# A four-layer graph network on one core: one table read for two purposes in a quarter of the edge units, and a norm placed beside products

### Which function is being tuned?

```python
# layer 2: attention over edges src -> dst
Q, K, V = enh @ Wq + bq, enh @ Wk + bk, enh @ Wv + bv       # 4 heads x 64
scores = einsum(Q[dst], K[src] + 0.2 * rel_w[edge_type]) / 8
w = softmax over the edges of one dst (scores)
agg = segment_sum(w * V[src], dst)
y = agg @ Wo + bo + h
x = x + (y - mean(y)) / sqrt(var(y) + 1e-5) * gamma + beta
# layer 3, for each of 4 heads
h = relu(layernorm(x))
feats = relu(h @ W1 + b1) @ W2 + b2                        # 64 per head
hid = relu(concat(feats[row], feats[col], elem) @ A1 + ab1) # 129 per head
w = exp(leaky_relu(hid @ A2 + ab2) - max)
x = x + segment_sum(w * feats[col], row) / segment_sum(w, row)
```

### What was edited?

1. Layer 2's scores: of each round's four units, three are gathered and spilled as before. The fourth (ALONE) gathers only the key half, 1 KB a row, into a tile of its own, and is not spilled. Its index is made by VectorE as 2n.
2. Layer 2's values: three units of a round are loaded from `v_edges`; GpSimd gathers the fourth from the value half of `tab_kv` (index 2n + 1).
3. Layer 2's norm moves into layer 3's node phase. Both norms are taken for 5 nodes at a time; the first group's before the products, those of group g + 1 while TensorE works on group g. ScalarE takes the square roots between its other work. The loops of VectorE and ScalarE over the groups are written out.
4. Layer 3 stores two tables: `tab_both` (774 columns: 516 as `tab_dst`, 256 of features, 2 of zeros) through SyncE, `tab_dst` (516) through GpSimd's queue. The staging tile has two halves.
5. Layer 3's scores: the fourth unit (BOTH) gathers `tab_both`, whose features ride along and are spilled by SyncE to `feats_edges`.
6. Layer 3's pooling: three units of a round are gathered, from the third part of `tab_both`'s rows (258 columns); the fourth is loaded by SyncE from `feats_edges`. ScalarE weights one tile of each unit, VectorE the other, as layer 2 did, and the accumulator's two additions stand around the weighting.

```diff
 layer_2_scores
-            gather_rows(pool, b["tab_kv"], c["other"][:, 1], lambda k, j: rows[:, k, j, :], got, keys_ready, spilled=spilled)
+            for u in range(NU):
+                k = u % RING
+                if u >= RING:
+                    pool.wait_ge(keys_ready, u + 1 - RING)
+                    if k != ALONE:
+                        pool.wait_ge(spilled[k], u // RING * 16)
+                for j in range(UT):
...
+                    if k == ALONE:
+                        pool.indirect_dma_start(rows_alone[:, j, :], None, b["tab_kv"].rearrange("n (k d) -> (n k) d", k=2), ...)
+                    else: ...
 layer_2_values
+            for u in range(ALONE, NU, RING):
+                if u >= RING:
+                    pool.wait_ge(weighted_ready, u + 1 - RING)
+                    pool.wait_ge(weighted_1, u + 1 - RING)
+                for j in range(UT):
+                    pool.indirect_dma_start(rows[:, ALONE, j, :], ... b["v_at"] ...)
...
-            center(step, h[:], None, moments, stats, var_ready)
-            for n in range(NB):
-                last = dve.scalar_tensor_tensor(h[:, n, :], h[:, n, :], stats[:, 0, n:n + 1], gamma[:], ALU.subtract, ALU.mult)
...
 layer_3_nodes
+            norm(0)
+            fill(0)
...
+            for g in range(groups):
                 for j in range(TG):
                     dve.wait_ge(turned, at(g, TG, j + 1))
...
+                if g + 1 < groups:
+                    norm(g + 1)
+                    fill(g + 1)
                 for hd in range(H):
...
 (ScalarE)
                     last.then_inc(hidden_ready, 1)
+                    if hd < 2 and g + 1 < groups:
+                        spread(g + 1, hd)
                     take_feats(g, hd)
 layer_3_scores
+            def spill(i):
+                sp.wait_ge(got[BOTH], at(i, 16 * UT, 16 * UT))
+                sp.dma_start(b["feats_edges"][:, bass.ds(i * UT, UT), :], rows_both[:, :, HA:HA + D]).then_inc(spilled, 16)
 layer_3_pool
+            def load(i):
+                wait_for(sp, weighted_ready, at(i, RING, 0))
+                wait_for(sp, weighted_1, at(i, RING, 0))
+                sp.dma_start(rows[:, BOTH, :, 0:D], b["feats_edges"][:, bass.ds(i * UT, UT), :]).then_inc(got[BOTH], 16)
...
-            gather_rows(pool, b["tab_feats"], c["other"][:, 0], lambda k, j: rows[:, k, j, :], got, weighted_ready)
+            for u in range(NU):
+                k = u % RING
+                if k == BOTH:
+                    continue
...
-                    for j in range(UT):
-                        last = dve.tensor_tensor(weighted[:, k, j, 0:D]...
+                    dve.tensor_tensor(weighted[:, k, 0, 0:D]...
```

More of the change, by code:

```diff
@@ L30 @@
 RING = 4
+ALONE = RING - 1
+BOTH = RING - 1
+FW = HA // 2
+assert 2 * FW == HA and D <= FW
 TILES = (E + NB * 127) // 128
@@ L1053, in spill @@
             def spill(i):
-                for k in range(RING):
+                for k in range(ALONE):
                     sp.wait_ge(got[k], at(i, 16 * UT, 16 * UT))
@@ L1513, in _ @@
         def _(sp):
+            sp.dma_start(gamma[:], bcast_rows(t["L2_gnn_gamma"], NR)).then_inc(gamma_loaded, 16)
             for hd in range(H):
@@ L1556, in body @@
                     last.then_inc(hidden_ready, 1)
+                    if hd < 2 and g + 1 < groups:
+                        spread(g + 1, hd)
                     take_feats(g, hd)
-            each_round(act, groups, body)
+            for g in range(groups):
+                body(g)
         @block.tensor
@@ L1610, in _, with moments_of, turn_over, norm @@
             step(dve.memset(b_rows[:], 0.0))
-            center(step, x[:], None, moments, stats, var_ready)
-            dve.wait_ge(std_ready, 1)
-            step(dve.reciprocal(stats[:, 2, :], stats[:, 2, :]))
+            dve.memset(both_out[:, :, :, HA + D:3 * FW], 0.0)
+            dve.tensor_scalar(b["feats_at"][:], c["other"][:, 0], 3.0, 2.0, ALU.mult, ALU.add)
+            dve.wait_ge(gamma_loaded, 16)
+            def moments_of(of, which, nodes):
+                for n in nodes:
+                    last = dve.bn_stats(moments[:, which, n, 0:6], of[:, n, :])
+                step(last)
+                for n in nodes:
+                    last = dve.bn_aggr(moments[:, which, n, 6:8], moments[:, which, n, 0:6])
+                step(last)
+                part = slice(nodes[0], nodes[-1] + 1)
+                dve.tensor_scalar(scales[:, which, part], moments[:, which, part, 7], 1e-5, None, ALU.add).then_inc(var_ready, 1)
+                return part
+            def turn_over(g, which, part):
+                dve.wait_ge(std_ready, 2 * g + which + 1)
+                step(dve.reciprocal(scales[:, which, part], scales[:, which, part]))
+            def norm(g):
+                nodes = range(g * TG, (g + 1) * TG)
+                part = moments_of(h, 0, nodes)
+                for n in nodes:
+                    last = dve.scalar_tensor_tensor(h[:, n, :], h[:, n, :], moments[:, 0, n, 6:7], gamma[:], ALU.subtract, ALU.mult)
+                step(last)
+                turn_over(g, 0, part)
+                for n in nodes:
+                    last = dve.scalar_tensor_tensor(x[:, n, :], h[:, n, :], scales[:, 0, n:n + 1], x[:, n, :], ALU.mult, ALU.add)
+                step(last)
+                moments_of(x, 1, nodes)
+                turn_over(g, 1, part)
+            def fill(g):
+                for j in range(TG):
+                    n = g * TG + j
+                    wait_for(dve, turned, at(g, TG, 0))
+                    dve.tensor_scalar(slots[:, j, :], x[:, n, :], moments[:, 1, n, 6:7], scales[:, 1, n:n + 1],
+                                      ALU.subtract, ALU.mult).then_inc(filled, 1)
+            norm(0)
+            fill(0)
             dve.wait_ge(edge_row_loaded, 16 * H)
@@ L1617, in _ @@
             dve.tensor_copy(b2[:], ps[0:HD, 7, 2 * H:3 * H]).then_inc(bias_ready, 1)
-            def body(g):
-                for j in range(TG):
-                    wait_for(dve, turned, at(g, TG, 0))
-                    n = g * TG + j
-                    dve.tensor_scalar(slots[:, j, :], x[:, bass.ds(n, 1), :].rearrange("p o d -> p (o d)"), stats[:, 0, bass.ds(n, 1)],
-                                      stats[:, 2, bass.ds(n, 1)], ALU.subtract, ALU.mult).then_inc(filled, 1)
+            for g in range(groups):
                 for j in range(TG):
@@ L1807, in body @@
                     act.copy(weighted[:, k, :, D:D + H], score[:, bass.ds((i * RING + k) * UT, UT), :]).then_inc(weights_ready, 1)
+                    unit_got(act, i, k)
+                    for hd in range(H):
+                        part = slice(hd * HD, (hd + 1) * HD)
+                        last = act.activation(weighted[:, k, 1, part], rows[:, k, 1, part], ACT.Copy,
+                                              scale=score[:, bass.ds((i * RING + k) * UT + 1, 1), hd])
+                    last.then_inc(weighted_1, 1)
             each_round(act, NIT, body)
```

180 lines of the change are left out of this document (117 added, 63 removed).

### Where does the old version spend its time?

One profiled execution on the slowest core, in us unless ns is written; L12 is line 12 of the kernel. 1 busy time (PEld: TensorE's weight loads), 2 busy tenths in 40 slices (PEclk: granted clock), 3 DMA queues, 4 the chain that ended last, 5 costly groups with the idle time before them and its releaser, 6 DMA issues. The chain is left out here.

```text
span 4408.2 us, 75423 instructions
## 1 busy us (share of the span) xinstructions
PE 2824.2 (64%) x12873; PEld 1894.8 (43%) x12874; DVE 3088.0 (70%) x8645; ACT 1917.8 (44%) x8960; POOL 2518.9 (57%) x2429
## 2 busy tenths in 40 slices
PE   0310666566667546988984777488677777566664
PEld 0210444333334434666662444355455655343342
DVE  7886444455556745877877888722599999877776
ACT  2000444477774003555553666021499999300000
POOL 1787777377777776666660000000377777577774
PEclk9955555699999877999997999798899999766665
DMA  1111000233333116888883555000366666333333
GB/s 66 31 17 21 26 1 2 77 105 105 105 105 65 28 48 181 277 270 268 271 272 96 155 154 154 25 35 36 108 184 184 184 184 184 96 104 104 103 103 92
DMA packets 251029, 509.73 MB, mean 116 GB/s; under 512 B 63426, under 2 KB 134569, under 8 KB 249974
## 3 DMA queue, kind: packets, MB, share of 16 engines
q0 software_dynamic: 136224, 351.69, 29.2%
q1 hardware_dynamic: 114580, 154.28, 11.2%
q10 hardware_dynamic: 170, 3.20, 0.2%
HBM read 422.43 MB, written 86.51 MB: 115 GB/s over the span
## 5 line engine op out<-in xcount | busy, mean ns | idle before, releaser
L181 POOL DMA_INDIRECT l3b_rows<-tab_dst,edge_others x440 | 497.1, 1130 | 947.7 <-SPq L106 814.0
L246 POOL DMA_INDIRECT rec_src<-front_src_sorted,front_src_place x416 | 466.6, 1122 | 210.5 <-issue 130.4
L181 POOL DMA_INDIRECT l2a_rows<-tab_kv,edge_others x440 | 418.3, 951 | 229.7 <-issue 111.4
L1690 ACT ACTIVATE l3b_hid<-l3b_hid 128x129 f32<-128x129 f32 x1760 | 519.9, 297 | 36.7 <-DVE l3b_hid L1751 31.5
L1715 PE MATMUL l3b_ps<-l_hid_src,l3b_sel_turned 126*128 x1760 | 443.0, 394 | 141.4 <-DVE l3b_hid L1745 141.3
L181 POOL DMA_INDIRECT l_rows<-tab_h,edge_others x440 | 416.3, 946 | 188.6 <-issue 132.2
L1819 PE MATMUL l3c_ps<-l3c_weighted,l3c_sel 128*125 128x260 f32 x880 | 387.4, 591 | 205.5 <-DVE l3c_sel L237 102.1
L181 POOL DMA_INDIRECT l3c_rows<-tab_feats,edge_others x440 | 426.5, 969 | 133.9 <-issue 89.4
L1715 PEld LDWEIGHTS l3b_ps<-l_hid_src,l3b_sel_turned 126*128 126x128 f32 x1760 | 317.7, 190 | 230.1 <-issue 192.9
L1819 PEld LDWEIGHTS l3c_ps<-l3c_weighted,l3c_sel 128*125 128x125 f32 x880 | 224.3, 282 | 368.1 <-issue 331.5
L917 PE MATMUL l_ps<-l_rows,l_sel 128*125 128x257 f32 x880 | 249.4, 407 | 176.3 <-DMA l_rows<-tab_h,edge_others 142.8
(11 more groups left out here) (359 smaller groups left out, 6980.7 us busy)
## 6 DMA issues: line engine op xcount, KB each, us to landing
v_edges<-l2a_rows SPq DMA_DIRECT2D x220, 256.0 KB
l2c_rows<-v_edges SPq DMA_DIRECT2D x220, 256.0 KB, 2.7
l_rows<-tab_h,edge_others POOLq DMA_INDIRECT x440
l2a_rows<-tab_kv,edge_others POOLq DMA_INDIRECT x440, 4.6
l3b_rows<-tab_dst,edge_others POOLq DMA_INDIRECT x440
l3c_rows<-tab_feats,edge_others POOLq DMA_INDIRECT x440, 2.8
rec_src<-front_src_sorted,front_src_place POOLq DMA_INDIRECT x416
tab_dst<-l3a_dst_out SPq DMA_DIRECT2D x5, 1259.8 KB
```

Of the source, the lines that this page charges most:

```text
L181: pool.indirect_dma_start(rows(k, j), None, table, bass.IndirectOffsetOnAxis(ap=index[:, tile:tile + 1], axis=0)).then_inc(got[k], 16)
L246: pool.indirect_dma_start(rec, bass.IndirectOffsetOnAxis(ap=place[:, k:k + 1], axis=0), records[:, k, :], None).then_inc(group_done[n % 2] ...
L1690: last = act.activation(units, units, ACT.Copy, accum_out=score[:, bass.ds((i * RING + k) * UT + j, 1), hd])
```

### What were the times without the change?

| | |
|---|---|
| runs | 4411.51 us median of 3 |
| the profiled execution | 4409.97 us, its span 4408.2 us |
| mean granted TensorE clock | 0.835 of full |
| busy | PE 64%, VectorE (DVE) 70%, ScalarE (ACT) 44%, GpSimd (POOL) 57% |
| layer 2's scores loop | 1690 to 2338 us |
| layer 2's values loop | 2385 to 2767 us |
| layer 2's norm, then layer 3's start | 2809 to 2856 us |
| layer 3's node products | 2856 to 3127 us |
| layer 3's scores loop | 3142 to 3786 us |
| layer 3's pooling loop | 3803 to 4375 us |

### Faster or slower?

Run time went down by 4.3%.

The changed kernel takes 4222.5 us (median of four runs, 4218.3 to 4225.5); the kernel before, run beside it, took 4411.9. The ratio is 0.957, 95% interval 0.9553 to 0.9587. The forecast was 4198, so 24 us of the gain that it counted on did not come. The total alone would fit rival A (4223) better than the forecast; only the stages tell the two apart. The profiled execution took 4218.32 us, its span 4216.5.

A forecast was written before the change was run, and what follows sets the result against it. Gather issue on GpSimd was taken to bound pooling, transfers layer 2's scores, VectorE layer 3's scores. Terms -58 + 1 + 0 - 30 + 6 + 3 + 0 - 135 = -213 gave 4198 us, range 4160 to 4265.

The forecast's parts named there:

- rival A: Layer 3's pooling: TensorE sets the pace at half clock, 8.2 us or more a round; total 4223; chance 0.13.
- Scores of layer 2: Layer 2's scores loop: fewer bytes bring a round from 11.56 to 10.5 us, TensorE then the limit; -58 us.
- rival B: Layer 2's scores loop: ring stays latency-bound, gain about 15 us; total 4241, or 4268 with values late; chance 0.13.
- Values of layer 2: Layer 2's values loop: the gathered unit lands in time, about one microsecond of cover; 0, bounds -3 to +27 us.
- The norms: Between layer 2's last product and layer 3's first turning: 30.8 us of VectorE's norm go, 0.8 charged for gamma; -30 us.
- Norms beside products: Layer 3's nodes: VectorE 3.4 us late in four groups, 2.0 given back each; +6 us, bounds -8 and +14.
- The last store: After layer 3's last node group: GpSimd's added 1.29 MB costs nothing beside SyncE's store, 11 us behind it; +3 us.
- Scores of layer 3: Layer 3's scores loop: VectorE stays full although a round moves 2.64 MB instead of 2.11; 0, bounds 0 to +20 us.
- Rivals C and D: Layer 3's scores turn transfer-bound: C at 205 GB/s, total 4273, chance 0.08; D below 171 GB/s, slower than before, chance 0.02.
- Pooling: Layer 3's pooling loop: six gathers a round instead of eight bring it from 10.2 to 7.75 us; -135 us.

### Why was the forecast right, and where it was not?

- **Scores of layer 2, -58 forecast, -36 measured: the step that failed.** "So transfers set the pace, through the ring" was wrong in its first half. I divided the bytes of a round by the rate of the old loop and got its round, which any loop gives for its own rate. The share of 0.89 looked like the proof of a limit; with the slots freed the same engines reached 0.93 and 302 GB/s, and TensorE's floor. What held the loop was the latency in a slot. The earlier trace rows already had it as the spill's landing ahead of GpSimd's gathers, and rival B named it. B's 15 us were too few: with fewer bytes the landings came sooner (rows 6.2 us after their first gather, now 5.7; spills 4.2 us after their issue, now 3.8). So bytes seem to act here through latency, in between my two pictures.
- **Values of layer 2, 0 forecast, +1 measured.** The gather has cover at its own count and, as shown, at twice that; the upper bound of 27 was far from it.
- **The norms, -30 forecast, -30.1 measured.** The 30.8 us of the earlier trace rows went, and the first group's norm, 11.32 us of VectorE's work, fitted into the 16 us that weights and barrier leave. It left no room: VectorE waited 3.47 us for gamma, and its slots were full 0.3 us before the turning.
- **Norms beside products, +6 forecast, +1.6 measured.** The 3.4 us late for node 2 are there as 3.19, four times, for the reason given: 12.8 us where I had 13.6. At the groups' ends, from the last node product to the next group's first on turned slots, 4.6 to 5.1 us became 2.7 to 2.8, 8.8 in four groups where I had 8. Both sizes held. What I had not counted is that the other, short waits for node results fell too, from 10.2 us in sum to 5.0; why they did, no run shows.
- **The last store, +3 forecast, +12 measured.** The mis-sized term. I took the value near the end where the second table goes out beside the first, from the share of 0.28. It came out at my other end, 1.29 MB / 0.116 = 11 us, but not by queueing behind the first: the two did run side by side, and GpSimd's store took 25.5 us by itself, well under the 116 GB/s that I had given it. That it came near 11 is luck. By the Trainium skill ("DMA: Bandwidth & Descriptors", the section named above) the queues of SyncE and GpSimd mostly take different engines; the share of 0.43 while both ran, against 0.30 for one, is in line with that, and still the term did not come near 0.
- **Scores of layer 3, 0 forecast, +0.5 measured.** VectorE is busy 636.66 us, as before. Rivals C and D fall: the wide rows went at 226 GB/s, above the 205 and 171 on which they rested.
- **Pooling, -135 forecast, -140 measured.** Six gathers set the bottom, the clock rose to 0.87, and the round lies between 7.5 and my 7.75. Rival A, a pace of half-clock products, fell: at 5.1 us a round TensorE has room. At 0.87 it still fell to half at times; that this cost anything, no run shows.

The misses in layer 2 (22) and at the store (9) make 31; pooling (5), the norms beside products (4) and the small stretches give 10 back: 21 in the profiled execution. The runs' median lies 4 us above that execution, where I had put it 1.5 above, and that makes the 24.

### What carries over to other kernels?

Bytes per round divided by the rate of that same loop always gives its round; it shows no limit. Nor does a sum of times from one gather of a slot to its next. Look instead at how long a slot stands free between its last release and its next gather: if that is the shortest time the trace knows, latency holds the loop, and to free the slots is worth more than to save bytes. A run in which nothing waits for the release, with all bytes in place, settles it. Where a short stop of TensorE stands in dense products, look for the small instruction on another engine that is queued behind a long one; to move it took away all 11.6 us that the norms cost among the products. What the clock adds or takes beside that has to be read from busy time.

### What did the runs show of the hardware?

- Gathers with a spill beside them reached 302 GB/s at a DMA share of 0.93, where 0.89 and 267 had looked full.
- Stores of 125 partitions ran at 115 to 117 GB/s with a share of 0.28 to 0.35, from one queue or two; cut at 112 partitions, the same bytes ran at 190 GB/s with 0.62.
- GpSimd's plain store of 1.29 MB from 125 partitions took 25.5 us, near 50 GB/s, while SyncE's stores of that shape ran at 117.
- In three kernels the node stage has the same 1030 matrix instructions. TensorE was busy 232.6, 234.7 and 224.4 us with them, at a granted clock of 0.89, 0.88 and 0.92; the last two have no stop over 2 us in the stage.
- A gather's issue followed the landing that it waited for by 0.74 us at the least, in 63 of 117 and 88 of 156 cases by just that.
- One gather of 128 rows kept GpSimd 948 ns for keys and values together (2 KB a row) and 950 for keys alone (1 KB), with 0.30 us to the next: the bytes of a row cost GpSimd nothing.
